# A sandwich of windowed attention and FFN on eight cores: the turn of the softmax maxima, the FFN preparation's loads and Q's bias are moved

## The edit

Four things are moved. In a slot, mT now comes behind the half blocks of `extra` (with a unit's Q, behind the first half of it), no longer ahead of them. V's blocks of the third group go whole into eight slots, no longer as halves over slots 26 to 42. A tile's loads for the FFN's preparation are issued in the middle of the tile before (the next stage's first tile in the middle of this stage's last), and those of tile (1, 0) in slot 311 of the attention. Q's scaled bias is computed by ScalarE, and the wait for it stands ahead of the first Q and no longer of the first K.

```diff
--- before.py
+++ after.py
@@ -113,7 +113,6 @@
     for c in range(4, 8):
         parts += kq(0, c) + kq(1, c) + late[len(late) * (c - 4) // 8 * 2:len(late) * (c - 3) // 8 * 2]
     spread(parts, 6, 25)
-    spread(vee(2, 0) + vee(2, 1), 26, 43)
     for i in range(4):
         extra[-6 + i] += [("l0", 8 + i), ("l1", 8 + i)]
         extra[2 * i].append(("ap", 8 + i))
@@ -140,6 +139,9 @@
                 extra[s0 - lead - 9 + 2 * i].append(("ap", t))
                 extra[s0 - lead - 7 + 2 * i].append(("tr", t))
             extra[s0 - lead - 10] += [("rs", BATCH_OF[4 * g]), ("nm", BATCH_OF[4 * g])]
+    whole = vee(2, 0) + vee(2, 1)
+    for i, s in enumerate((27, 29, 30, 32, 34, 35, 37, 39)):
+        extra[s] += whole[2 * i:2 * i + 2]
     for k in range(4):
         s0 = 245 + 14 * k
         extra[s0 - 2].append(("ld", 0, k))
@@ -147,6 +149,7 @@
             extra[s0 + 4 + (3 * i + 1) // 2].append((step, 0, k))
     for i in range(16):
         extra[50 + 11 * i].append(("cast", i % 2 + 1, i // 2))
+    extra[311].append(("ld", 1, 0))
     for s, piece in ((270, 6), (273, 7), (288, 4), (290, 5), (292, 0), (294, 2), (308, 1), (309, 3)):
         extra[s].append(("w1", piece))
     for s, piece in ((303, 0), (304, 2), (322, 1), (322, 3)):
@@ -163,9 +166,9 @@
         u, r = divmod(s - 7, 5)
         if 0 <= u < NU and r < 4:
             order += [("PV", u, 2 * r), ("PV", u, 2 * r + 1)]
+        order += extra[s]
         if s % 5 == 3 and (s + 2) // 5 < NU:
             order.append(("mT", (s + 2) // 5))
-        order += extra[s]
     return order
 
 
@@ -187,10 +190,10 @@
             step_of, m = (i - len(H_EARLY), 5) if s == 0 else (i, 8)
             if s + 1 < NST and step_of >= 0:
                 k, r = divmod(step_of, m)
-                if r == 0:
-                    order.append(("ld", s + 1, k))
                 if r == m // 2:
                     order += [(step, s + 1, k) for step in PREP[:4]]
+                    if k < 3 or s + 2 < NST:
+                        order.append(("ld", s + 1 + (k + 1) // 4, (k + 1) % 4))
                 if r == m - 1:
                     order += [(step, s + 1, k) for step in PREP[4:]]
         if s + 1 < NST:
@@ -656,8 +659,6 @@
                 v.scalar_tensor_tensor(nm[:, i:i + m], mv[:].rearrange("p (i two) -> p i two", two=2)[:, i:i + m, 0],
                                        -1.0, rs[:, i:i + m], op0=ALU.mult, op1=ALU.mult)._wait_ge(
                     s_rs, n + 1).then_inc(s_nm, 1)
-                if n == 1:
-                    v.tensor_scalar_mul(bqs[:], bq[:], 0.125)._wait_ge(s_const, 16 * 5).then_inc(s_set, 1)
             elif kind == "pt" and it[2] == 1:
                 t = it[1]
                 v.tensor_copy(turn_view(t, 1), turn_bank(t, 1).rearrange("p (c t) -> p c t", c=4))._wait_ge(
@@ -792,7 +793,8 @@
                 g, c = name[1], name[2]
                 out = ps_J[use[name] % 2]
                 if name == ("k", 0, 0):
-                    a.wait_ge(s_const, 16 * 5)
+                    a.activation(bqs[:], bq[:], ACT.Copy, scale=0.125)._wait_ge(s_const, 16 * 5).then_inc(s_set, 1)
+                if name == ("q", 0, 0):
                     a.wait_ge(s_set, 6)
                 if name[0] == "k":
                     t0, m = tiles_of(g)[0], 128 * len(tiles_of(g))
```

## The program it belongs to

```python
def attn(h):
    q = split_heads((h @ Wq.T + bq) / 8)
    k = split_heads(h @ Wk.T + bk)
    v = split_heads(h @ Wv.T + bv)
    # query i sees the keys |i - j| <= 256
    probs = softmax(where(valid, einsum('bhcqd,bhckd->bhcqk', q, window(k)), -inf))
    return merge_heads(einsum('bhcqk,bhckd->bhcqd', probs, window(v)))

def ffn(h):
    return relu(h @ W1 + b1) @ W2 + b2

x = x + layernorm(attn(layernorm(x)))
x = x + layernorm(ffn(layernorm(x)))
```

## Baseline

| What | before |
|---|---|
| median (lowest to highest of 3 runs) | 1720.67 us (1718.88 to 1722.21) |
| the profiled execution: time, span of its slowest core | 1720.35 us, 1718.8 us |
| spans of all cores, granted TensorE clock | 1712.8 to 1718.8 us, 0.989 to 0.993 |
| busy: TensorE, VectorE, ScalarE, GpSimd | 96%, 57%, 41%, 19% |
| chain that ended last, by engine | TensorE 87%, VectorE 6%, DMA 2%, ScalarE 2% |
| TensorE busy, 130 to 400 us and 900 to 1700 us | 262.99 of 270 us, 800.00 of 800 us |
| TensorE busy, matmuls, granted clock, 840 to 860 us | 9.34 of 20 us, 31, 0.66 |
| the same, 860 to 880 us | 17.17 of 20 us, 80, 1.00 |

### One profiled run, no edit

The page is one execution under the profiler, slowest core; times in us unless marked ns, Lnnn a source line. Parts: engine busy times, 40 slices in busy tenths (PEclk is TensorE's granted clock), DMA queues, the critical chain, the costliest instruction groups (busy, mean ns, idle before and its releaser), DMA issues.

```text
span 1718.8 us, 29337 instructions; the slowest of 8 cores (1712.8 to 1718.8 us)
## 1 busy us (share of the span) xinstructions
PE 1642.9 (96%) x11460; PEld 740.2 (43%) x11460; DVE 987.2 (57%) x1594; ACT 707.7 (41%) x1004; POOL 333.9 (19%) x374
## 2 busy tenths in 40 slices
PE   4899999999999999989799999999999999999997
PEld 2344444444444444444344444444444444444443
DVE  3667888878888878897253524435334253452222
ACT  3455675766666676667221312213123132131211
POOL 2133444444444444444100000000000000000000
PEclk9999999999999999999899999999999999999999
DMA  9612454555645412445642343323334234333102
GB/s 219 122 50 55 81 124 75 93 109 94 119 74 118 75 44 75 115 157 173 220 129 105 110 98 112 109 98 123 74 123 118 79 112 108 112 105 78 50 6 80
DMA packets 131890, 177.20 MB, mean 103 GB/s; under 512 B 68912, under 2 KB 101808, under 8 KB 128944
## 3 DMA queue, kind: packets, MB, share of 16 engines
q1 hardware_dynamic: 126096, 135.48, 26.7%
q0 software_dynamic: 5664, 39.85, 12.4%
HBM read 132.31 MB, written 67.11 MB: 116 GB/s over the span
## 4 chain that ended last, share of the span: by engine, by line
PE 87%; DVE 6%; DMA 2%; issue 2%; ACT 2%; SPq 0%; DVEq 0%; ACTq 0%
PE ps L596 26%; PE ps L576 23%; PE ps L557 12%; PE ps L548 6%; PE ps L451 5%; PE ps L513 5%; PE ps L485 4%; PE ps L496 3%; DMA cl_sb<-ctx 2%; DVE neg_sb L671 1%; PE ps L474 1%; PE ps L528 1%; DVE neg_sb L674 1%; DMA xe_sb<-x 1%; ACT pT_sb L788 1%
## 5 line engine op out<-in xcount | busy, mean ns | idle before, releaser
L576 PE MATMUL ps<-x2T_sb,w_sb 128*128 128x512 bf16 x1952 | 426.0, 381 | 13.5 <-DVE ha_sb L718 10.7
L788 ACT ACTIVATE pT_sb<-ps 128x1024 bf16<-128x1024 f32 x320 | 327.2, 1023 | 213.2 <-PE ps L496 173.8
L866 POOL TENSOR_TENSOR pT_sb<-pT_sb,masks_sb 128x512 bf16<-128x512 bf16 (+1 forms) x320 | 307.7, 962 | 471.0 <-ACT pT_sb L788 470.9
L671 DVE TENSOR_REDUCE neg_sb<-ps 128x2 f32<-128x1024 f32 (+2 forms) x256 | 304.6, 1190 | 84.4 <-PE ps L451 84.1
L576 PEld LDWEIGHTS ps<-x2T_sb,w_sb 128*128 128x128 bf16 x1952 | 191.5, 98 | 246.7 <-DVE ha_sb L718 11.2
L596 PE MATMUL ps<-w2a_sb,hb_sb 128*128 128x512 bf16 x1024 | 226.2, 379 | 0.0
L725 DVE TENSOR_TENSOR f_sb<-ps,b_sb 128x1024 f32<-128x1024 f32 x32 | 39.2, 1224 | 298.8 <-PE ps L596 298.8
L596 PEld LDWEIGHTS ps<-w2a_sb,hb_sb 128*128 128x128 bf16 x1024 | 100.3, 98 | 120.7
L557 PE MATMUL ps<-xnT_sb,wk_sb 128*128 128x512 bf16 (+1 forms) x576 | 143.5, 377 | 6.2 <-ACT kT_sb L800 3.6
L557 PE MATMUL ps<-xnT_sb,wq_sb 128*128 128x512 bf16 (+1 forms) x576 | 135.8, 363 | 9.0 <-DVE v_sb L703 0.8
L548 PE MATMUL ps<-wv_sb,xnT_sb 128*128 128x512 bf16 x544 | 138.9, 380 | 2.0 <-ACT qT_sb L807 0.8
(11 more groups left out here) (80 smaller groups left out, 1401.1 us busy)
## 6 DMA issues: line engine op xcount, KB each, us to landing
x_sb<-x SPq DMA_DIRECT2D x62, 512.0 KB, 5.4
ctx<-cx_sb SPq DMA_DIRECT2D x64, 256.0 KB, 2.7
cl_sb<-ctx SPq DMA_DIRECT2D x32, 512.0 KB, 5.5
x<-x_sb SPq DMA_DIRECT2D x32, 512.0 KB, 3.0
xo_sb<-x SPq DMA_DIRECT2D x32, 512.0 KB, 3.8
o<-f_sb SPq DMA_DIRECT2D x32, 512.0 KB, 2.9
w1b<-w POOLq DMA_DIRECT2D x8, 1024.0 KB, 11.5
w2b<-w POOLq DMA_DIRECT2D x8, 1024.0 KB, 11.3
```

Source lines behind the costliest of these rows:

```text
L576: mm = pe.matmul(ps_h[n % 4], w1[:, ci * 1024 + e8 * 128:ci * 1024 + e8 * 128 + 128], x2T[:, e8 * 512:e8 * 512 + 512], start=(e8 == 0), st ...
L671: v.reduce_max(nb[:, 2 * p:2 * p + 2], ps_S.rearrange("p (h k) -> p h k", h=2)[:, :, 0:n], axis=AX, negate=True)._wait_ge(s_S, pair_no(u, ...
L788: a.activation(pT[u % 2][:, 1024 * p:1024 * p + 1024], ps_T, ACT.Exp)._wait_ge(s_T, pair_no(u, p)).then_inc(s_ex, 1)
L866: g.tensor_tensor(part, part, mask, op=ALU.mult)._wait_ge(s_ex, pair_no(u, p)).then_inc(s_mk, 1)
```

## On the chip

Run time went down by 0.98%.

The changed kernel takes 1703.3 us (1702.82 to 1704.37), the one before 1720.12 us: a ratio of 0.9902, with a 95% interval of 0.9885 to 0.9919.

What follows compares the result with a forecast made beforehand. TensorE, busy 96% of the span, was taken to set the end, so only its idle time counted. Terms -10.7 - 2.5 + 3 + 4.5 made -5.7 us, taken as -9: 1711.5 us, between 1704 and 1718.

Steps and rivals of the forecast that it cites:

- 10.2 us gained at the start of the FFN: FFN's start: 10.7 us wait for h's eviction and about 2.5 us of slow clock go, 3 us of waits come.
- 4.5 us lost in the attention: Attention: mT behind a half block makes a following whole block wait out an eviction, 0.53 to 0.62 us each, about 4.5 us.
- evictions that hide and a load that lands in time: Allowance: some evictions hide behind waits already there and the next tile's load may land in time, taking -5.7 to -9 us.
- some 2.5 us of slow clock: FFN's start: matmuls take 301 ns there and 215 ns after; with no hole about 2.5 us go.
- a price of 3 us for the next tile: FFN's start: the next tile's load starts among the same transfers and needs the buffer the tile before frees; 3 us of waits.
- The earlier loads of the later stages: Later FFN stages: they show no waits, so their earlier loads give nothing.
- seven places: Attention slots 4, 9, 14, 19, 29, 34, 39: a whole block takes the bank the split one just filled; about 4.5 us lost.
- nothing everywhere else: Attention's other units: the evictions have a slot to finish, so moving mT costs nothing.
- Q's bias on ScalarE: Bias computed on ScalarE: a tiny operation behind two tiles of normalisation, worth nothing.

## Review

### Why the prediction was half right, and too small

The prediction had two terms that mattered: 10.2 us gained at the start of the FFN, and 4.5 us lost in the attention. They make -5.7 us; the forecast of -9 allowed for evictions that hide and a load that lands in time, which no row priced. Measured were -11.0 and -7.0 us.

**The start of the FFN was right.** The prediction said that VectorE stood before the statistics of a late tile, that TensorE waited 10.7 us behind it for an eviction of h, and that the earlier load would take this away with some 2.5 us of slow clock, at a price of 3 us for the next tile; net 10.2 us. The stretch from the last PV to the first matmul with w2 fell from 50.2 to 39.2 us, and the loads moved alone gave 1709.9 us (0.9950 of before). TensorE's wait went from 13.5 to 2.1 us on the slowest cores, and the granted clock between 840 and 860 us from 0.66 to 1.00. Over all cores the terms come out nearly as priced: TensorE's waits in this stretch fell from 11.9 to 2.9 us, and the matmuls at the lower clock (1.2 GHz for 10 to 14 us on every core before, for 3.4 us on a single core after) cost some 2.2 us more than at full speed before and 0.2 after (an estimate from the starts of the matmuls, 0.216 us apart at full speed). The tile after it does start among the weight loads, as forecast; VectorE stands 3.6 us before it on the slowest core, and TensorE waits 2.1. The earlier loads of the later stages were said to be worth nothing, and so it is: from the first matmul with w2 to the end it takes 838.2 us before and 838.1 after. But of the other tiles of the first stage the prediction saw only a price: with the first tile's load moved alone the stretch took 41.7 us, so their loads are 2.6 of the 11 us.

**The attention had the wrong sign.** The step that failed: the prediction took TensorE's listed idle time for all that could be won, so it priced only evictions that the move exposes, 4.5 us in seven places, and put the move at nothing everywhere else. Measured, the attention fell by 7.0 us. A loss of the size forecast was there: with the move made only from slot 43 on, the kernel took 1697.0 us, and the attention 5.1 us less than with the whole change. That the size fits is partly luck. From the first S to the eleventh turn, on core 0, TensorE's waits for a bank rose only from 4.8 to 6.5 us; those of S for VectorE, which the prediction did not have, rose from 5.0 to 7.1. Three of the seven places (slots 29, 34 and 39) cost about 1.0 us each, not 0.6, and in the first four the waits were there before. What was missed is a gain of some 12 us in the units after that (7.0 + 5.1). In the steady part, from the 21st to the 57th turn, the attention fell from 418.5 to 407.8 us (medians over the cores): 0.30 us a unit.

**The main cause of that gain** is that TensorE used to stall at mT for the maxima, and then worked off the waits that stand ahead of Q's block with nothing left to cover them. In the kernel before, VectorE's last write of the maxima and the weight load of Q behind mT read:

```profile
510.25 1.04 DVE L682 SCALAR_TENSOR_TENSOR mh_sb<-neg_sb,mh_sb 128x8 bf16<-128x8 f32 x1
```

```profile
511.86 0.56 PEld L557 LDWEIGHTS ps<-xnT_sb,wq_sb 128*128 128x128 bf16 x4 [0.28 <-issue]
```

The maxima were written at 511.29 us, mT started at 511.35, and Q 0.54 us later; before Q's weights the weight loads stood for 0.28 us for which no releaser is known ("issue"). Dropping the five waits ahead of Q that earlier blocks had already waited out, and nothing else, cut mT to Q from 0.532 to 0.234 us and took 9.2 us from the attention (1711.1 us, 0.9953), while the stall at mT itself stayed. In the changed kernel Q's waits come while PV runs, which covers them (PV to Q 0.313 us), and its half block (0.86 us) gives VectorE the time to finish the maxima: mT starts 0.79 us after they are written (median of the units between 200 and 650 us), before 0.06.

The trace of the kernel before holds the test by itself. VectorE's last write takes 1.04 us in the unit shown, and GpSimd is masking beside it:

```profile
510.09 1.15 POOL L866 TENSOR_TENSOR pT_sb<-pT_sb,masks_sb 128x512 bf16<-128x512 bf16 x1 [1.70 <-ACT pT_sb L788]
```

Of its 512 such writes (64 units, 8 cores), the 458 that start while GpSimd is at work take 1.04 to 1.07 us and end some 0.05 us behind GpSimd's instruction; the other 54 take 0.19 to 0.20 us. In such a unit the maxima are early and nothing stalls, with the five waits in place:

```profile
672.28 0.20 DVE L682 SCALAR_TENSOR_TENSOR mh_sb<-neg_sb,mh_sb 128x8 bf16<-128x8 f32 x1
```

```profile
672.81 0.47 PE L513 MATMUL ps<-v_sb,pT_sb 128*128 128x65 bf16 x10
673.12 0.39 PE L474 MATMUL ps<-ident_sb,mh_sb 128*128 128x128 bf16 x4
673.34 1.03 PE L557 MATMUL ps<-xnT_sb,wq_sb 128*128 128x512 bf16 x4
```

PV to mT is 0.31 us and mT to Q 0.22 there, and so in 37 of the 38 such units after the first 100 us. So the waits cost time only behind a stalled mT, and the stall comes from the write that GpSimd holds up.

It is not that long matmuls ahead of mT cover its weight load: with mT one slot later, directly behind PV's short matmuls, PV to mT was 0.317 us and mT to Q 0.224. That kernel still took 1714.3 us, since S then waits for VectorE 63 times in place of 27 on the cores compared. The place behind the first half of Q fits both: the maxima are there, and the slot stays long enough for VectorE.

**Why the profile hid it.** The prediction read the list of waits, in which mT has 0.9 us and S's waits for VectorE's maxima 11.9 and 1.7 us in all, and the busy share of 96%, and concluded that nothing could be won in the attention. But TensorE's busy time ends where the modelled end of a matmul lies; PV's group of 0.47 us is shown as running until 511.38, past the start of mT at 511.35. So the 0.13 us of the stall count as busy. Of the 0.30 us behind mT, 0.16 count as busy too, and 0.14 us are idle, too short for the list of waits. The Trainium skill, "Perfetto Trace Analysis", section "Tensor Engine Instruction (MATMUL, LD_WEIGHTS)", says that the end time of TensorE is estimated; this trace agrees, with PV's shown end past mT's start, and 1642.9 us busy before and 1629.5 after for the same 11460 matmuls. Its section "Identifying Dependency Chains" says that an instruction that waits on several engines may have semaphore instructions put ahead of it; here the program itself puts five waits ahead of Q, and they cost 0.30 us behind a stall (0.532 to 0.234 us without them), and nothing that shows elsewhere.

**What was not isolated.** Q's bias on ScalarE was forecast as worth nothing, and no run tried it alone. The 1.1 us by which the first S came later are hardly clear of the scatter: the kernels that open as the changed one take 45.2 to 46.4 us to it, those that open as the one before 44.7 to 45.3. In the early units the banks and the uneven slots were only undone together. That VectorE's write would be short, and mT on time, with GpSimd's mask elsewhere was not tried in a run; it is read from the units where it is so.

### What to carry to other kernels

Judge a busy TensorE by start-to-start times of its groups, compared with the columns that they stream: gaps of 0.13 to 0.30 us stood in no list of waits here, and 0.37 us in each unit made most of what the attention gained. Where TensorE must stall for another engine's result, put work whose waits are already satisfied ahead of the stall, and let no pile of waits follow it; drop waits that an earlier instruction of the same engine implies. When a tiny instruction takes five times its usual time, look at what ran beside it before working around its result. A load that an in-order engine stands before belongs ahead of the bulk loads; here the next tile's loads, issued earlier and ahead of a store, gave 2.6 us more.

### What the hardware showed that was not expected

Five satisfied waits behind a stalled matmul cost 0.30 us, about 60 ns each (an estimate, 0.30 / 5), while the like number ahead of V's and K's blocks cost nothing to be seen: in the kernel before, PV to V's first half takes 0.317 us, as PV to K's second half, which has no such waits, takes 0.312; and V to K takes 0.874 us, hardly more than the 0.86 of Q's four matmuls of the same size. And VectorE's last small write of the maxima, 8 elements a partition, takes 1.04 us in the unit shown, where the like-sized copy before it takes 0.19: started while GpSimd is masking, it ended some 0.05 us behind GpSimd's instruction in 458 of 458 cases, and it took 0.19 to 0.20 us in all 54 others. That is what mT waited for.
